# A limit of two gathers under way in the edge stage of a graph network, with a semaphore for each gather

## The chip, the cores and the metric

The kernel runs on one core of one Trainium2 chip. The metric is the device time of the whole program in microseconds, as the median of three runs. The profile is that of one execution.

## What is computed

Four graph layers over 6250 nodes of 128 features and 200,000 edges, each followed by a residual addition and a layer norm. Only the fourth works edge by edge; it is the stage that the change touches:

```python
row, col = (edge_index[0], edge_index[1])
xc = x[row]
xn = x[col]
h = jax.nn.relu(xc @ W1[:d] + xn @ W1[d:] + b1)
mask = jax.nn.sigmoid(h @ W2 + b2)[:, 0]
seg_sum = jax.ops.segment_sum(mask, row, num_segments=n)
w = mask / (seg_sum[row] + 1e-09)
agg = jax.ops.segment_sum(w[:, None] * xn, row, num_segments=n)
...
out_emb = jnp.where((deg > 0)[:, None], 0.5 * x + 0.5 * agg, x)
return jax.nn.relu(out_emb @ Wl + bl)
```

## The kernel before

The program sorts the edges, builds an adjacency matrix, runs the first three layers with it, and then calls `edge_attention` for the fourth. Layer 2 leaves behind, for each node, u = x @ W1[:d] + b1 and v = x @ W1[d:] in SBUF, and writes the pair (v, x) as one row of 256 float32 (1 KB) into a table in HBM, `edge_table`.

`edge_attention` goes over the sorted edges in chunks of 128, one edge to a partition. A step handles three groups of G = 4 chunks. Groups 0 and 1 (`FAR`) have their partner nodes anywhere, so (v, x) of each edge is fetched from the table: one indirect DMA for each chunk, 128 rows of 1 KB, 128 KB in all, issued by GpSimd (line 1671). Group 2 (`NEARBY`) has its partners within two tiles of nodes, and gets them by matrix products. So there are 8 gathers in a step. The steps are unrolled by two (h is 0 or 1 and picks the half of each buffer); two steps run ahead of the loop, and the loop `turns` does the rest. The `got` buffer has a place for each (h, g, k), 16 in all, and one semaphore `s_got[h][g]` counted the four gathers of a group, 16 for each.

Every engine runs its own copy of the step in its own order, tied by semaphores:

- VectorE opens step t by copying the row numbers for step t + 1 (`stage_rows`, line 1726, two copies, one per group), then builds one-hots (line 1733), then takes group 0, 1, 2. For a far group it waits for u's products and for the group's four gathers, and adds the two (line 1767, called z here), makes the scores (line 1777), and between them adds the sums of the step before into the accumulator (line 1751).
- GpSimd waits in step t for the row numbers (`s_rows`) and for the buffer half to be free (`s_agg`), and issues four gathers, then the same for group 1. Its program in this stage is nothing else. Because the row numbers are staged a step early, it works on the gathers of the step that VectorE does next.
- ScalarE makes the sigmoid (line 1865) and scales the one-hots (line 1871). TensorE makes the products (lines 1820 to 1826) and the sums (line 1837).
- SyncE's queue fetches, once in each step, four blocks of 128 KB that are broadcast to all partitions (lines 1685 and 1686) and the plan of a later step.

The order within an engine is the order of the code; no scheduler moves anything.

Of the kernel before, what the change touches and what calls it, by code (L numbers as in the profile page):

```python
# [1593 lines left out]
def edge_attention(nc, m):  # L1594
# [6 lines left out]
    G = 4  # L1601
    FAR, NEARBY, KINDS = (0, 1), 2, (0, 1, 2)
    AW = D + 1
    ROW = 2 * D
    with ExitStack() as ctx:
        sb = lambda n, s, d: ctx.enter_context(nc.sbuf_tensor("ea_" + n, s, d))
        sem = lambda n: nc.alloc_semaphore("ea_" + n)
# [3 lines left out]
        row_s = sb("row_stage", [P, 2, 2, G], I32)  # L1611
        spare = m.x_last[:, :, :].rearrange("p t d -> p (t d)")
        GOT, NEAR = 4 * G * (ROW + 4), G * (D + 4)
        got = spare[:, 0:GOT].rearrange("p (h g k w) -> p h g k w", h=2, g=2, k=G)
# [15 lines left out]
        s_v, s_ones, s_rows, s_near_x, s_add, s_seen, s_seen_sp, s_seen_dve, s_seen_pe, s_read, s_read_pe = (  # L1630
            sem(n) for n in ("v", "ones", "rows", "near_x", "add", "seen", "seen_sp", "seen_dve", "seen_pe", "read", "read_pe"))
        s_hot_t, s_u, s_z, s_dot, s_mask, s_hot, s_hot_m, s_agg = (
            [sem(f"{n}{g}") for g in KINDS] for n in ("hot_t", "u", "z", "dot", "mask", "hot", "hot_m", "agg"))
        s_steps, s_low = ([sem(f"{n}{h}") for h in (0, 1)] for n in ("steps", "low"))
        s_got = [[sem(f"got{h}{g}") for g in FAR] for h in (0, 1)]
        block = ctx.enter_context(nc.Block())

        def load(eng, h, c0, n):


            return nc.values_load_multi_w_load_instructions(steps[0:1, h, c0:c0 + n], engines=(eng.engine,), min_val=0, max_val=SC + G,
                                                            skip_runtime_bounds_check_because="the plan holds tiles and columns")[1]
# [7 lines left out]
        def turns(eng, step, first=(0, 1), after=None):  # L1650


            for t in first:
                step(t, t, 0, t)
            end = trips(eng)
            with eng.Fori(1, end) as i:
                for h in (0, 1):
                    step(i * 2 + h, h, i, 2 + h)
            if after:
                after(end)  # L1660

        @block.gpsimd
        def _(gp):
            def step(t, h, i, seen):
                for g in FAR:
                    gp.wait_ge(s_rows, t * 2 + (g + 1))
                    if seen >= 2:
                        gp.wait_ge(s_agg[g], t - 1)
                    gp.sem_inc(s_seen, 1)
                    for k in range(G):  # L1670
                        nc.gpsimd.indirect_dma_start(got[:, h, g, k, 0:ROW], None, m.table, bass.IndirectOffsetOnAxis(ap=row_s[:, h, g, k:k + 1], axis=0)).then_inc(s_got[h][g], 16)  # L1671
            nc.gpsimd.iota(ramp[:, :, :], pattern=[[1, P], [0, G]], base=0, channel_multiplier=0, allow_small_or_imprecise_dtypes=True).then_inc(s_ones, 1)
            turns(gp, step)

# [35 lines left out]
        def _(dve):  # L1710
# [12 lines left out]
            def stage_rows(base, h):  # L1723
                for g in FAR:
                    c = nc.s_assert_within(base[g], 0, SC, skip_runtime_bounds_check_because="the plan holds columns")
                    nc.vector.tensor_copy(row_s[:, h, g, :], row_of[:, bass.ds(c, G)]).then_inc(s_rows, 1)

            def one_hots(base, t, h, seen):
                for g in KINDS:
                    if seen >= 1:  # L1730
                        dve.wait_ge(s_hot_m[g], t)
                    c = nc.s_assert_within(base[g], 0, SC, skip_runtime_bounds_check_because="the plan holds columns")
                    nc.vector.tensor_tensor(hot[:, h, g, :, :], lo16[:, bass.ds(c, G)].unsqueeze(1).broadcast_to([P, P, G]), ramp[:, :, :], ALU.is_equal).then_inc(s_hot[g], 1)

            def transposed(g, h, t=None):
                flat = lambda x: x.rearrange("p k e -> p (k e)")
                ins = nc.vector.tensor_scalar(flat(hot_t[:, g, :, :]), lo[:, h, g, :], m.row_ids[:, 0:1], None, ALU.is_equal)  # L1737
                if g == NEARBY:
                    for a in (0, 1):
                        ins = nc.vector.tensor_scalar(flat(hot_d[:, a, :, :]), rel[:, h, :], m.row_ids[:, a:a + 1], None, ALU.is_equal)  # L1740
                ins.then_inc(s_hot_t[g], 1)

            def add(t, g, k, tile, home, seen):


                if k == 0:
                    dve.wait_ge(s_agg[g], t)
                if seen >= 2 or g or k:
                    dve.wait_ge(s_add, t * 12 + (g * G + k + 4))
                dst = m.acc[:, bass.ds(tile_at(tile), 1), :].rearrange("p o w -> p (o w)")  # L1750
                ins = nc.vector.tensor_tensor(dst, dst, psa[:, home, k, 0:AW], ALU.add)  # L1751
                ins.then_inc(s_add, 1)

            def step(t, h, i, seen):
                dve.wait_ge(s_steps[1 - h], i * 16 + (16 + 16 * h))
                dve.sem_inc(s_seen_dve, 1)
                v = load(dve, 1 - h, 16, 16)
                dve.sem_inc(s_read, 1)
                base = v[12:15]
                stage_rows(base, 1 - h)  # L1760
                one_hots(base, t, 1 - h, seen)
                for g in KINDS:
                    adds = [lambda k=k: add(t, g, k, v[4 * g + k], (h + 1 + g) % 2, seen) for k in range(G)] if seen >= 1 else [lambda: None] * G
                    dve.wait_ge(s_u[g], t + 1)
                    if g in FAR:
                        dve.wait_ge(s_got[h][g], i * (16 * G) + 16 * G)
                        nc.vector.tensor_tensor(z[:, g, :, :], psz[:, g, :, :], got[:, h, g, :, 0:D], ALU.add).then_inc(s_z[g], 1)
                        adds[0]()
                        dve.wait_ge(s_z[g], t + 1)
                    else:  # L1770
                        adds[0]()
                        dve.wait_ge(s_near_x, t + 1)
                    if seen >= 1:
                        dve.wait_ge(s_mask[g], t)
                    for k in range(G):
                        score = z[:, g, k, :] if g in FAR else psv[:, k, 0, :]
                        ins = nc.vector.scalar_tensor_tensor(z[:, g, k, :], score, 0.0, m.w32[:, :], ALU.max, ALU.mult, accum_out=dot[:, g, k:k + 1])  # L1777
                        if k == G - 1:
                            ins.then_inc(s_dot[g], 1)
                        if k in (0, 2):  # L1780
                            adds[1 + k // 2]()
                    if g == 0:
                        dve.wait_ge(s_low[1 - h], i * 64 + (64 + 64 * h))
                    transposed(g, 1 - h, t)
                    adds[3]()
# [17 lines left out]
            for g in KINDS:  # L1803
                transposed(g, 0)
            turns(dve, step, after=after)

        @block.tensor
# [172 lines left out]
def program(nc, a, out):  # L1980
    with ExitStack() as ctx:
# [43 lines left out]
        m.x_last, m.xs = m.xs, m.x_next  # L2025
        m.acc = m.agg_t[:, 0:NT * (D + 1)].rearrange("p (t w) -> p t w", w=D + 1)
        run(edge_attention)
        m.y = m.x_last
        run(finish, out)
# [19 lines left out]
```

## Time and profile before

| what | value |
|---|---|
| median of 3 runs | 4416.92 us (4416.36 to 4420.0) |
| the profiled execution's own time | 4415.9 us |
| its span, first to last instruction | 4414.2 us |
| gathers, first to last start | 2747.03 to 4304.53 us, 1088 of them |
| busy in the whole span: PE, DVE, ACT, POOL | 3590.0, 3198.8, 2152.1, 1523.3 us |
| mean granted TensorE clock | 0.873 |

Times in the rows are microseconds from the start of the span, durations are in microseconds unless marked ns. The edge stage takes up the last third of the span: 1088 gathers are 136 steps of 8. PE is TensorE, DVE is VectorE, ACT is ScalarE, POOL is GpSimd, SP is SyncE. Behind a row of the timeline stands in brackets how long the engine had been idle and what ended that. The names in the rows are those of memory: `xs` is the space that holds `got`, and `slot_src` the one that holds z. The gathers run on queue q0, SyncE's transfers on q1. The profile shows a gather's instruction on POOL and the packets on the DMA engines, but no time of landing for an indirect DMA.

### The profile page before, as it was taken

How to read it: one execution, taken by the hardware profiler on the slowest of the kernel's cores; microseconds unless marked ns; L12 is line 12 of the kernel's file. 1: busy time of each engine (PE TensorE's matmuls, PEld its weight loads, DVE VectorE, ACT ScalarE, POOL GpSimd, SP SyncE). 2: the span in 40 equal slices, each digit the busy share in tenths (PEclk: the TensorE clock that was granted, in tenths of full speed). 3: DMA queues.
4: the chain of work that ended last, by engine and by line, in shares of the span. 5: the costliest groups of instructions: out<-in, count | busy, mean ns of one | idle time of the engine just before them, and what ended most of it. 6: DMA issues, size and time to landing. Idle time of an engine off the chain costs nothing. (4 is left out here: it accounts for less than half of the span.)

```text
span 4414.2 us, 95769 instructions
## 1 busy us (share of the span) xinstructions
PE 3590.0 (81%) x20539; PEld 2450.7 (56%) x20540; DVE 3198.8 (72%) x13026; ACT 2152.1 (49%) x6722; POOL 1523.3 (35%) x1354
## 2 busy tenths in 40 slices
PE   4867774698888999986997996888888888888884
PEld 2356673333333444433444445777777777778773
DVE  8888887699888888873003005888888888888876
ACT  0067785266677888872003003444444444444444
POOL 0057774100000000001002002776777776767760
PEclk8855555699999999997998998999999999999996
DMA  1001112001111222224884882444444444444451
GB/s 31 1 5 7 7 7 57 17 34 42 67 68 76 93 93 101 93 94 174 302 281 161 305 291 83 136 139 134 139 139 135 139 140 133 139 134 139 139 128 37
DMA packets 223319, 490.20 MB, mean 111 GB/s; under 512 B 51737, under 2 KB 139696, under 8 KB 222880
## 3 DMA queue, kind: packets, MB, share of 16 engines
q1 hardware_dynamic: 156757, 342.16, 22.6%
q0 software_dynamic: 66336, 145.89, 12.0%
q14 instruction: 189, 1.55, 0.1%
q8 instruction: 37, 0.61, 0.1%
HBM read 388.91 MB, written 99.00 MB: 111 GB/s over the span
## 5 line engine op out<-in xcount | busy, mean ns | idle before, releaser
L1671 POOL DMA_INDIRECT xs<-edge_table,ea_row_stage x1088 | 1097.8, 1009 | 472.6 <-issue 307.9
L1837 PE MATMUL ea_psa<-xs,slot_dst 128*128 128x129 f32 x3264 | 459.2, 285 | 241.3 <-DVE agg_t L1751 239.9
L1837 PEld LDWEIGHTS ea_psa<-xs,slot_dst 128*128 128x128 f32 x3264 | 416.3, 195 | 276.2 <-DVE agg_t L1751 267.7
L1226 PE MATMUL a_agg_ps<-a_adj_ring,parts 128*128 128x512 f16 (+1 forms) x2548 | 523.4, 369 | 45.8 <-DMA a_adj_ring<-adjacency 45.8
L1871 ACT ACTIVATE slot_dst<-ea_onehot,ea_mask 128x128 f32<-128x128 f16 x1632 | 535.3, 399 | 13.2
L1025 PE MATMUL ab_agg_ps<-ab_adj_stage,parts 128*128 128x512 f16 x1911 | 529.3, 387 | 0.0
L1751 DVE TENSOR_TENSOR agg_t<-agg_t,ea_psa 128x129 f32 x1632 | 462.8, 284 | 83.1 <-PE ea_psa L1837 67.9
L1865 ACT ACTIVATE ea_mask<-ea_dot,b 128x4 f32<-128x4 f32 x408 | 121.4, 297 | 811.8 <-DVE slot_src L1777 806.2
L450 ACT ACTIVATE dst_step<-iota,dst_low_bias 128x128 f16<-128x128 f16 x1188 | 357.9, 398 | 217.8 <-PEq L470 214.4
L1366 POOL TENSOR_TENSOR parts<-xs,parts 128x896 f16<-128x896 f32 x7 | 13.2, 1883 | 1223.5 <-ACT parts L1360 1223.5
L1098 ACT ACTIVATE ab_src_off<-iota,ab_neg_src 128x128 f16<-128x128 f16 x712 | 282.4, 397 | 299.5 <-PE ab_adj_ps L1046 140.1
L1226 PEld LDWEIGHTS a_agg_ps<-a_adj_ring,parts 128*128 128x128 f16 x2548 | 242.1, 98 | 327.2 <-DMA a_adj_ring<-adjacency 46.4
L993 DVE TENSOR_SCALAR ab_dst_hot_middle<-iota,slot_dst 128x512 f16<-128x512 f16 x1218 | 396.5, 351 | 0.0
L1132 ACT ACTIVATE ab_adj_stage<-ab_adj_ps 128x512 f16<-128x512 f32 x637 | 372.0, 605 | 17.2 <-PE ab_adj_ps L1051 15.4
L1820 PE MATMUL ea_psv<-vx,xs 128*128 x1088 | 361.0, 417 | 0.0
L1046 PE MATMUL ab_adj_ps<-ab_dst_hot_middle,ab_src_hot_middle 128*128 128x512 f16 x1218 | 338.1, 384 | 15.8 <-DVE ab_dst_hot_middle L993 6.1
L1822 PE MATMUL ea_psv<-vx,xs 128*128 x1088 | 349.1, 405 | 0.0
L1025 PEld LDWEIGHTS ab_agg_ps<-ab_adj_stage,parts 128*128 128x128 bf16 x1911 | 190.1, 99 | 228.5 <-issue 18.4
L1826 PE MATMUL ea_psz<-parts,ea_onehot_t 128*128 x2176 | 298.7, 281 | 19.3 <-DVE ea_onehot_t L1737 18.7
L1777 DVE SCALAR_TENSOR_TENSOR slot_src<-slot_src,w 128x128 f32<-128x128 f32 x1088 | 290.2, 285 | 0.1
L1037 PE MATMUL ab_adj_ps<-ab_dst_hot_first,ab_src_hot_first 128*128 128x512 f16 x637 | 218.3, 390 | 83.0 <-DVE ab_dst_hot_first L993 48.4
L425 POOL TENSOR_TENSOR record_rows<-both_parts 128x64 f32<-128x64 f32 x98 | 181.3, 1850 | 295.1 <-ACT both_parts L456 295.0
(379 smaller groups left out, 6694.2 us busy)
## 6 DMA issues: line engine op xcount, KB each, us to landing
a_adj_ring<-adjacency SPq DMA_DIRECT2D x182, 896.0 KB, 4.6
ea_low_rows<-low_rows SPq DMA_DIRECT2D x411, 128.0 KB
adjacency<-ab_adj_stage SPq DMA_DIRECT2D x91, 512.0 KB, 2.6
adjacency<-ab_adj_stage SPq DMA_DIRECT2D x91, 384.0 KB, 2.3
ea_near_rows<-near_rows SPq DMA_DIRECT2D x137, 128.0 KB
xs<-edge_table,ea_row_stage POOLq DMA_INDIRECT x1088
edge_table<-vx SPq DMA_DIRECT2D x12, 512.0 KB, 2.9
out<-vx SPq DMA_DIRECT2D x6, 448.0 KB
```

Source lines behind the costliest of these rows:

```text
L450: ins = nc.scalar.activation(step[:, h, k, :], m.iota128h[:, :], ACT.Sign, bias=m.lo_bias[:, bass.ds(n * K + k, 1)])
L993: return nc.vector.tensor_scalar(dst[:, k, :], m.iota512[:, :], float(t * SPAN), m.slot_dst[:, bass.ds(c, 1)], ALU.add, ALU.is_equal)
L1025: ins = nc.tensor.matmul(agg_ps[:, :], lhs(r, t), stage[:, k, :], start=start and r == 0, stop=stop and r == parts - 1)
L1046: nc.tensor.matmul(ps[:, k, :], src_m[:, k, :], dst_m[:, k, :], start=False, stop=False).then_inc(s_used_m[k], 1)
L1132: nc.scalar.activation(stage[:, k, :], ps[:, k, :], ACT.Copy, accum_out=col(m.out_deg, n * TG + k)).then_inc(s_taken[k], 1)
L1226: ins = nc.tensor.matmul(ps[:, h, 0:width], lhs(r, t), ring[:, g % SLOTS, k * DB:k * DB + width], start=t == 0 and r == 0, stop=t == NT - ...
L1671: nc.gpsimd.indirect_dma_start(got[:, h, g, k, 0:ROW], None, m.table, bass.IndirectOffsetOnAxis(ap=row_s[:, h, g, k:k + 1], axis=0)).then_ ...
L1751: ins = nc.vector.tensor_tensor(dst, dst, psa[:, home, k, 0:AW], ALU.add)
L1820: nc.tensor.matmul(psv[:, k, :, :].rearrange("p c d -> p (c d)"), hot_d[:, 0, k, :], pair(0), start=True, stop=False)
L1822: ins = nc.tensor.matmul(psv[:, k, :, :].rearrange("p c d -> p (c d)"), hot_d[:, 1, k, :], pair(1), start=False, stop=True)
L1837: ins = nc.tensor.matmul(psa[:, home, k, 0:AW], hot_m[:, g, k, :], what, start=True, stop=True)
L1871: ins = nc.scalar.activation(hot_m[:, g, k, :], hot[:, h, g, :, k], ACT.Copy, scale=mask[:, g, k:k + 1])
```

## The change

Ahead of each gather stands a wait, so that at most two are under way: gather k of a group waits for gather k - 2 of the group, and the first two wait for the last two of the group before, back through the step before. For that each gather has a semaphore of its own (16 in place of 4), and VectorE waits for four of them where it waited for one. An increment of `s_seen`, which nobody waits for, stands between each wait and its gather. In the loop GpSimd has a few register instructions more, for the values that are waited for. No instruction changes its place.

```diff
-        s_got = [[sem(f"got{h}{g}") for g in FAR] for h in (0, 1)]
+        s_got = [[[sem(f"got{h}{g}{k}") for k in range(G)] for g in FAR] for h in (0, 1)]
...
                     for k in range(G):
-                        nc.gpsimd.indirect_dma_start(got[:, h, g, k, 0:ROW], None, m.table, bass.IndirectOffsetOnAxis(ap=row_s[:, h, g, k:k + 1], axis=0)).then_inc(s_got[h][g], 16)
+                        if k >= 2:
+                            gp.wait_ge(s_got[h][g][k - 2], i * 16 + 16)
+                        elif g:
+                            gp.wait_ge(s_got[h][0][G - 2 + k], i * 16 + 16)
+                        elif h:
+                            gp.wait_ge(s_got[0][1][G - 2 + k], i * 16 + 16)
+                        elif seen >= 2:
+                            gp.wait_ge(s_got[1][1][G - 2 + k], i * 16)
+                        gp.sem_inc(s_seen, 1)
+                        nc.gpsimd.indirect_dma_start(got[:, h, g, k, 0:ROW], None, m.table, bass.IndirectOffsetOnAxis(ap=row_s[:, h, g, k:k + 1], axis=0)).then_inc(s_got[h][g][k], 16)
...
                     if g in FAR:
-                        dve.wait_ge(s_got[h][g], i * (16 * G) + 16 * G)
+                        for k in range(G):
+                            dve.wait_ge(s_got[h][g][k], i * 16 + 16)
                         nc.vector.tensor_tensor(z[:, g, :, :], psz[:, g, :, :], got[:, h, g, :, 0:D], ALU.add).then_inc(s_z[g], 1)
```

## Rows read from the trace of the kernel before

**Rows 1.** The page, costliest groups: the gathers (count, busy, mean ns, idle before)
```profile
L1671 POOL DMA_INDIRECT xs<-edge_table,ea_row_stage x1088 | 1097.8, 1009 | 472.6 <-issue 307.9
```

**Rows 2.** Busy time by stretch, edge stage: PE, PEld, DVE, ACT, POOL, clock, DMA share, GB/s
```profile
2747.00:4305.00 1558.00, 1319.26 (x8624) 1216.07 (x8624) 1314.14 (x6456) 719.30 (x2150) 1097.08 (x1088) 0.94 0.46 137
```

**Rows 3.** Waits in the edge stage: us in total, times, longest
```profile
POOL xs L1671 <- issue: 307.5, 954, 2.0
POOL xs L1671 <- DVE ea_row_stage L1726: 152.7, 131, 4.9
DVE slot_src L1767 <- DMA xs<-edge_table,ea_row_stage: 24.1, 12, 5.6
```

**Rows 4.** Timeline of POOL, from 3519 on: start, duration, what, idle before it
```profile
3519.11 0.95 POOL L1671 DMA_INDIRECT xs<-edge_table,ea_row_stage  x1 [0.30 <-issue]
...
3523.63 1.08 POOL L1671 DMA_INDIRECT xs<-edge_table,ea_row_stage  x1 [0.86 <-DVE ea_row_stage L1726]
3525.02 0.95 POOL L1671 DMA_INDIRECT xs<-edge_table,ea_row_stage  x1 [0.30 <-issue]
...
3534.95 0.95 POOL L1671 DMA_INDIRECT xs<-edge_table,ea_row_stage  x1 [1.12 <-DVE ea_row_stage L1726]
```

**Rows 5.** Timeline of DVE, the same step: row copies and z of group 1
```profile
3522.54 0.29 DVE L1726 COPY ea_row_stage<-slot_dst 128x4 int32 x2
...
3526.49 0.68 DVE L1767 TENSOR_TENSOR slot_src<-ea_psz,xs 128x512 f32<-128x512 f32 x1
...
3533.96 0.29 DVE L1726 COPY ea_row_stage<-slot_dst 128x4 int32 x2 [0.37 <-issue]
```

**Rows 6.** Timeline of POOL, first step: the first and the eighth gather
```profile
2747.03 1.19 POOL L1671 DMA_INDIRECT xs<-edge_table,ea_row_stage  x1 [11.71 <-DVE ea_row_stage L1726]
...
2756.57 0.95 POOL L1671 DMA_INDIRECT xs<-edge_table,ea_row_stage  x1 [0.31 <-issue]
```

**Rows 7.** Timeline of DVE, first step: z that waits for the eighth gather
```profile
2759.35 0.69 DVE L1767 TENSOR_TENSOR slot_src<-ea_psz,xs 128x512 f32<-128x512 f32 x1 [1.25 <-DMA xs<-edge_table,ea_row_stage]
```

**Rows 8.** Groups by line, edge stage: the row copies (count, busy, mean ns)
```profile
L1726 DVE COPY ea_row_stage<-slot_dst 128x4 int32 x270 | 39.4, 180 | 26.8 <-issue 26.0
```

**Rows 9.** Busy time by stretch after the first gather, which is alone (columns of rows 2)
```profile
2748.50:2749.00 0.50, 0.50 (x4) 0.50 (x4) 0.50 (x2) 0.00 (x0) 0.48 (x1) 0.50 0.20 41
2749.00:2749.50 0.50, 0.50 (x5) 0.50 (x3) 0.50 (x4) 0.00 (x0) 0.50 (x1) 0.50 0.67 221
2749.50:2750.00 0.50, 0.50 (x4) 0.50 (x4) 0.50 (x2) 0.00 (x0) 0.23 (x1) 0.50 0.01 0
```

**Rows 10.** Busy time by stretch after the gather of 3519.11 (columns of rows 2)
```profile
3520.50:3520.75 0.25, 0.00 (x0) 0.00 (x0) 0.25 (x3) 0.00 (x0) 0.25 (x1) 1.00 0.00 0
3520.75:3521.25 0.50, 0.00 (x0) 0.00 (x0) 0.50 (x4) 0.11 (x1) 0.50 (x1) 1.00 0.77 238
3521.25:3521.75 0.50, 0.00 (x0) 0.00 (x0) 0.50 (x2) 0.47 (x2) 0.20 (x2) 1.00 0.07 25
```

**Rows 11.** DMA queues, 3524.25 to 3527.25: packets, MB, share (no other queue moved)
```profile
q1 hardware_dynamic: 365, 0.34, 74.1%
```

**Rows 12.** DMA queues, 3527.25 to 3528.5, gathers' queue
```profile
q0 software_dynamic: 47, 0.15, 42.3%
```

**Rows 13.** DMA queues, 3528.5 to 3529.0, gathers' queue
```profile
q0 software_dynamic: 40, 0.12, 63.5%
```

**Rows 14.** Timeline of POOL and of SP's queue, the burst at 3626
```profile
3625.22 1.39 SPq L1685 DMA_DIRECT2D ea_low_rows<-low_rows  x3
...
3625.95 0.95 POOL L1671 DMA_INDIRECT xs<-edge_table,ea_row_stage  x1 [1.11 <-DVE ea_row_stage L1726]
...
3627.20 1.02 POOL L1671 DMA_INDIRECT xs<-edge_table,ea_row_stage  x1 [0.31 <-issue]
```

**Rows 15.** DMA queues, 3626 to 3629.75, gathers' queue
```profile
q0 software_dynamic: 71, 0.18, 15.1%
```

**Rows 16.** DMA queues, 3629.75 to 3630.5, gathers' queue
```profile
q0 software_dynamic: 47, 0.12, 42.3%
```

**Rows 17.** Busy time by stretch, TensorE at its lower clock (columns of rows 2)
```profile
4296.00:4297.00 1.00, 1.00 (x5) 0.91 (x4) 0.96 (x3) 0.00 (x0) 0.69 (x2) 0.50 0.85 78
```

## The prediction

> **What bounds the kernel now.** I read the page's costliest groups first: the gathers are the largest group of instructions, 1088 at a mean of 1009 ns [rows 1]. The reader should see that they are GpSimd's whole program in this stage and that almost all of its idle time is the short "issue" gap. Then the busy time by stretch: the edge stage runs from 2747 to 4305, 1558 us, which is 136 steps of 11.45 us. In it VectorE is busy 1314 us (9.66 a step), TensorE 1319 us (9.70 a step) and GpSimd 1097 us (8.07 a step) [rows 2].
>
> No engine is full, so the waits come next. A gather is preceded by a gap of 0.3 us when nothing holds it (307.5 us over 954 gathers), and once in a step GpSimd waits for VectorE's row copy (152.7 us over 131). VectorE waited for gathers in only 12 places, 24.1 us in all [rows 3]. So the present pace is set by VectorE together with TensorE and ScalarE, and the gathers keep up, with little room: a gather costs 1.009 + 0.3 = 1.31 us, eight are 10.5 us, and the step is 11.45. The timelines of one step show this: the gather of 3525.02 stands 1.39 us behind the one of 3523.63, the first gathers of two steps stand at 3523.63 and 3534.95 [rows 4], and the row copies that release them at 3522.54 and 3533.96, 11.42 us apart [rows 5].
>
> **The number that the change turns on** is the latency of a gather, from the start of its instruction to its semaphore. At a pace of one in about 1.3 us a latency of 2.6 us or more means that over two are under way before, and that the new wait will hold. The profile has no landing time for an indirect DMA, so I take it from three other places.
>
> First, a waiter. The eighth gather of the first step starts at 2756.57 and has no broadcast traffic beside it [rows 6]; VectorE, which was idle for it, starts z at 2759.35 [rows 7]. That is 2.78 us for a gather whose instruction took 0.95. Second, the packets. The first gather of all is alone: it starts at 2747.03 with an instruction of 1.19 us, so it ends at 2748.22, and its packets run from about 2748.85 to 2749.5 [rows 6, 9], that is 0.6 to 1.3 us after the instruction's end. The gather of 3519.11 ends at 3520.06 and has its packets from 3520.75 to about 3521.3 [rows 4, 10], 0.7 to 1.3 us after its end, though others were issued right before and behind it. So a gather's own latency in quiet doesn't depend on how many stand behind it, and holding gathers back won't make it shorter. With the mean instruction of 1.009 in place of 0.95 it is 2.84 us; I take 2.80 for the semaphore itself, since 2759.35 has VectorE's start in it (0.04 is my allowance).
>
> Third, the burst. Once in a step SyncE's four broadcasts come in. From 3524.25 to 3527.25 only they moved data [rows 11], although the gather of 3523.63 was due at 3525.4. A gather is 131 KB. From 3527.25 to 3528.5 gathers moved 0.15 MB [rows 12], so that one ended near 3528.35, and by 3529.0 another 0.12 MB had come [rows 13], so the gather of 3525.02 ended near 3528.95. In quiet their data would have ended 2.3 to 2.4 us after their starts, at 3526.05 and 3527.3. The delays are 2.3 and 1.65 us. At the burst of 3625.22 the same working for the gathers of 3625.95 and 3627.20 [rows 14] gives ends near 3629.55 and 3630.4 [rows 15, 16] against 3628.25 and 3629.55: 1.3 and 0.85 us. (Of the 0.18 MB in rows 15 some 0.02 belong to the gather before.)
>
> The Trainium skill's page "DMA: Bandwidth & Descriptors", section "Anatomy of one DMA — SWDGE (gpsimd) path", gives 2.0 us plus bytes over 436 GB/s, an estimate of 2.30 us for 128 KB. The 2.78 us here is more. By the page's figure the sum below would come out 4 x 0.5 = 2.0 us a step lower, at about 4760 us.
>
> **The change, part by part.** *The wait.* Gather n now starts when n - 2 has landed, plus what GpSimd needs to get from a released wait to its instruction. That price is in the trace: the first copy of 3533.96 takes 0.18 us [rows 8], so it ends at 3534.14, and the gather starts at 3534.95 [rows 4, 5]: 0.81 us. At the 131 waits of this kind [rows 3] it is 0.80 to 0.91. Its lower bound is the 0.30 us gap of a gather with nothing to wait for [rows 3]. I take 0.80, because the new wait has the same form: a wait, an increment, a gather. One link is thus 2.80 + 0.80 = 3.60 us, and two links run side by side, so in quiet a gather starts each 1.80 us, against 1.31 that GpSimd needs and 1.43 that the step allows (11.45 / 8). Each of the two chains has four links in a step: 14.4 us. The burst adds its delay once to each chain; the mean of the four delays above is 1.5, I take 1.6. The step becomes 16.0 us.
>
> *Who is behind the wait.* On GpSimd only gathers are. VectorE waits for z of group 1 until the eighth gather lands, and with it the whole step of VectorE, TensorE and ScalarE. They can't become the longer chain: from z of group 1 to the next row copy VectorE takes 3533.96 - 3526.49 = 7.5 us [rows 5], and those copies feed gathers that are due only a whole step, 16 us, after the present ones. Nor does the freeing of the buffer half hold: it asks for sums of two steps before. The pace is then that of the gathers alone.
>
> *The rest.* The increments are sequencer work in the wait's shadow; if the wait were already met they'd stand in the 0.30 us gap, where the two waits and the increment at each group's head stand now without making it longer. The register instructions the same. VectorE's three more waits lie in its new idle time; uncovered they could cost some 0.05 us each, 6 in a step, 0.3 us. At the end of the stage z of the last step follows its gather sooner, since VectorE is no longer behind: some 6 us less. GpSimd's rare longer gaps (2.0 us the longest [rows 3], once in 13 steps) may now hide in waits, up to 16 us in all; I leave them in.
>
> Sum: 136 x (16.0 - 11.45) = 619 us, less 6: 613. On the profiled execution's own 4415.9 that is 5029; the median of the runs is 1 us higher: **5030 us**.
>
> **The bounds.** Link from 2.78 + 0.30 = 3.08 to 3.04 + 0.90 = 3.94 (an instruction of 1.2 us, and the late form of the release); burst delay from 0.85 to 2.3. All low: 12.3 + 0.85 = 13.2 a step, 4650 us. All high: 15.8 + 2.3 = 18.1, 5315 us. Not all will stand at one end together; the forecast's own range is 4720 to 5240.
>
> **The rivals.** *No change, the landing comes before GpSimd asks.* If the semaphore rose about 2.5 us after the start and a released wait cost nothing over the 0.30 gap, a gather would still start each 1.31 to 1.4 us, the burst's delay would be made good in GpSimd's slack, and the time would stay at 4417. It decides at a link of 2 x 1.43 = 2.87 us with no burst. For it speaks only that the wait's price on a DMA's semaphore isn't shown; against it the 2.78 us, which already fill it alone, and the delays of up to 2.3 us. Chance 0.04.
>
> *Faster, by calmer queues.* With two gathers at most behind it, SyncE's burst would end earlier, and gathers would never be late in a heap. All that VectorE loses to gathers today is 24.1 us [rows 3], so 4393 us would be the best. It needs a link under 2.87 too. Chance 0.02.
>
> *The latency falls when fewer are under way.* The same page of the Trainium skill, section "Latency and other measured facts", says that a lighter load on HBM makes the fixed cost of a DMA smaller. As a mechanism here: the packets would start earlier behind the instruction, the link at its lower bound of 3.08 us and a burst of 0.85, 13.2 us a step, 4650 us. The first gather, alone, and the one of 3519.11 speak against it, since both have their packets 0.6 to 1.3 us after the instruction's end [rows 9, 10]. Chance 0.06.
>
> *TensorE falls to its lower clock.* It will idle some 6 us in each step in place of under 2, and after idle stretches the granted clock has been 0.50, which is 1.2 GHz, with TensorE full [rows 17]. Were it so for the whole step, its 9.7 us would be 19.4 and it would set the pace: 136 x 7.95 more, 5490 us. But with a step of 16 us it would be at work nearly all the time at that clock, which brings the clock back, and a few microseconds at 1.2 GHz disappear in its slack. Chance 0.04.
>
> **How the numbers follow.** The forecast has 0.84. The predicted time is its own, 5030. The range should leave out no more than 2 in 10: 4700 to 5260 takes in the forecast's range with a little of both neighbours. About 0.2% is what a measurement of this kernel can tell from no change. Faster 0.02, within it 0.04, slower 0.94.
>
> **What would show it.** In the new profile gathers start in a rhythm of about 1.8 us, with idle gaps of about 0.8 us on average that a DMA ended; POOL's busy time is unchanged at about 1098 us while the stage is 2180 us long; VectorE waits 4 to 5 us a step at z of group 1 for the gathers; the row copy no longer holds GpSimd. If GpSimd's gaps stay at 0.3 us, the landing is earlier than I hold. If they are there but the step is under 14 us, the release price of 0.80 was too high; if over 17.5, the burst hits both chains harder than the two examples. A TensorE at 0.5 clock and full would show the last rival.

## The result and the profile after

The median went from 4416.64 us to 4978.28 us (8 runs each, taken together): a ratio of 1.127, 95% interval 1.126 to 1.128, slower by 562 us. The profiled execution took 4982.0 us, with a span of 4980.1, against 4415.9 before: 566 us more.

The page's row of the gathers in the kernel after, and the busy time of its edge stage (columns of [rows 2]):

```profile
L1680 POOL DMA_INDIRECT xs<-edge_table,ea_row_stage x1088 | 1058.4, 973 | 1080.9 <-DMA xs<-edge_table,ea_row_stage 835.6
```

```profile
2750.00:4880.00 2130.00, 1515.08 (x8680) 1375.90 (x8680) 1332.05 (x6494) 717.44 (x2166) 1058.38 (x1088) 0.86 0.34 100
```

Set against [rows 1, 2]: GpSimd's busy time is even a little less (1058 for 1097 us), while its idle time before gathers rose from 473 to 1081 us, and most of that was ended by a gather's landing. VectorE's and ScalarE's busy times are nearly the same (1332 and 717 us for 1314 and 719), and the whole program moves the same bytes; only the stage is longer, 2130 us for 1558. The waits in the edge stage (us in total, times, longest) answer to [rows 3]:

```profile
POOL xs L1680 <- DMA xs<-edge_table,ea_row_stage: 835.6, 591, 4.5
...
DVE slot_src L1777 <- DMA xs<-edge_table,ea_row_stage: 591.4, 144, 9.0
...
POOL xs L1680 <- issue: 233.6, 496, 4.7
...
POOL xs L1680 <- DVE ea_row_stage L1735: 11.8, 1, 11.8
```

The wait for VectorE's row copy, 131 times a step's end before, is there once, at the start. VectorE's wait for gathers went from 24 to 591 us, 4.3 us a step: 136 of its 144 waits are at z of group 1 (580 us), the other 8 at z of group 0. The bound has moved from VectorE and its partners to the chain of gathers. Since each gather now has a semaphore of its own, the profile can also tell a gather's time from issue to landing, which it could not before:

```profile
DMA to landing us min/median/max: 2.6/2.8/7.7
```

The rhythm is seen in GpSimd's timeline (start, duration, what, idle before it), beside [rows 4]:

```profile
3553.08 0.95 POOL L1680 DMA_INDIRECT xs<-edge_table,ea_row_stage  x1 [1.25 <-DMA xs<-edge_table,ea_row_stage]
3554.36 0.94 POOL L1680 DMA_INDIRECT xs<-edge_table,ea_row_stage  x1 [0.33 <-issue]
3557.45 0.95 POOL L1680 DMA_INDIRECT xs<-edge_table,ea_row_stage  x1 [2.15 <-DMA xs<-edge_table,ea_row_stage]
3559.16 0.94 POOL L1680 DMA_INDIRECT xs<-edge_table,ea_row_stage  x1 [0.77 <-DMA xs<-edge_table,ea_row_stage]
3560.95 0.94 POOL L1680 DMA_INDIRECT xs<-edge_table,ea_row_stage  x1 [0.84 <-DMA xs<-edge_table,ea_row_stage]
3562.64 1.02 POOL L1680 DMA_INDIRECT xs<-edge_table,ea_row_stage  x1 [0.75 <-DMA xs<-edge_table,ea_row_stage]
3564.40 0.94 POOL L1680 DMA_INDIRECT xs<-edge_table,ea_row_stage  x1 [0.73 <-DMA xs<-edge_table,ea_row_stage]
```

Read every second row: 3557.45 to 3560.95 is 3.50 us, 3559.16 to 3562.64 is 3.48. I call this the link: from the start of a gather to the start of the one two places on, which waits for it. These two are quiet, with no burst in them. Across the burst, 3553.08 to 3557.45 is 4.37 and 3554.36 to 3559.16 is 4.80. VectorE in the same step (answers to [rows 5]):

```profile
3552.60 0.23 DVE L1735 COPY ea_row_stage<-slot_dst 128x4 int32 x2
3553.80 0.68 DVE L1777 TENSOR_TENSOR slot_src<-ea_psz,xs 128x512 f32<-128x512 f32 x1
3560.30 0.69 DVE L1777 TENSOR_TENSOR slot_src<-ea_psz,xs 128x512 f32<-128x512 f32 x1 [3.74 <-DMA xs<-edge_table,ea_row_stage]
```

z of group 0 doesn't wait, z of group 1 waits 3.74 us for the eighth gather.

From the starts of all gathers of the timeline (steps 2 to 134) I worked out the link, start to start of the gather two places on, for each place in the step:

```text
place in the step     0     1     2     3     4     5     6     7
median link, us     3.50  3.50  3.60  3.51  3.57  4.80  4.61  3.50
```

Six places are quiet, two take the burst, one in each chain. The two chains (even and odd places) add up to 15.28 and 15.31 us. Gathers don't stand evenly, though. Of the 1088 gaps before them only 591 were ended by a landing; 22% are no longer than 0.35 us, since the second gather of a pair often finds its wait met once GpSimd is free for it.

### The profile page after: what moved, and what is told of

It reads as the page before. It is cut to its first block and busy times, and to the rows that moved or that the text cites. A ratio compares the mean times of both kernels' runs of the same rounds, so it can differ in the third digit from the quotient of the medians.

```text
span 4980.1 us, 97330 instructions
## 1 busy us (share of the span) xinstructions
PE 3777.6 (76%) x20539; PEld 2604.3 (52%) x20540; DVE 3207.9 (64%) x13026; ACT 2144.2 (43%) x6722; POOL 1484.2 (30%) x1354
## 3 DMA queue, kind: packets, MB, share of 16 engines
q0 software_dynamic: 66336, 145.89, 10.4%
## 5 line engine op out<-in xcount | busy, mean ns | idle before, releaser
L1680 POOL DMA_INDIRECT xs<-edge_table,ea_row_stage x1088 | 1058.4, 973 | 1080.9 <-DMA xs<-edge_table,ea_row_stage 835.6
L1847 PE MATMUL ea_psa<-xs,slot_dst 128*128 128x129 f32 x3264 | 562.9, 326 | 612.7 <-DVE agg_t L1760 611.4
L1847 PEld LDWEIGHTS ea_psa<-xs,slot_dst 128*128 128x128 f32 x3264 | 496.2, 228 | 678.3 <-DVE agg_t L1760 669.9
L1777 DVE TENSOR_TENSOR slot_src<-ea_psz,xs 128x512 f32<-128x512 f32 x272 | 187.2, 688 | 591.4 <-DMA xs<-edge_table,ea_row_stage 591.4
L1830 PE MATMUL ea_psv<-vx,xs 128*128 x1088 | 370.4, 426 | 0.3 <-DVE xs L1749 0.3
L1836 PE MATMUL ea_psz<-parts,ea_onehot_t 128*128 x2176 | 350.5, 314 | 23.6 <-DVE ea_onehot_t L1746 20.6
L1832 PE MATMUL ea_psv<-vx,xs 128*128 x1088 | 351.5, 407 | 0.0
L1836 PEld LDWEIGHTS ea_psz<-parts,ea_onehot_t 128*128 128x128 f32 x2176 | 321.9, 227 | 29.1 <-issue 26.4
```

What stands on the lines that cost most here:

```text
L1830: nc.tensor.matmul(psv[:, k, :, :].rearrange("p c d -> p (c d)"), hot_d[:, 0, k, :], pair(0), start=True, stop=False)
L1832: ins = nc.tensor.matmul(psv[:, k, :, :].rearrange("p c d -> p (c d)"), hot_d[:, 1, k, :], pair(1), start=False, stop=True)
L1836: ins = nc.tensor.matmul(psz[:, g, k, :], hot_t[:, g, k, :], of(m.u, tile_at(tiles[k])), start=True, stop=True)
L1847: ins = nc.tensor.matmul(psa[:, home, k, 0:AW], hot_m[:, g, k, :], what, start=True, stop=True)
```

## The experiments

All compare with the kernel before on the same chip; differences in microseconds are against its median there (4408 to 4413 us). In every limit the three lines of the wait are written for n gathers back.

**One under way.**

```diff
-                        if k >= 2:
-                            gp.wait_ge(s_got[h][g][k - 2], i * 16 + 16)
...
+                        p = g * G + k - 1
+                        at = p % (2 * G)
+                        if p >= 0:
+                            gp.wait_ge(s_got[h][at // G][at % G], i * 16 + 16)
+                        elif h:
+                            gp.wait_ge(s_got[0][at // G][at % G], i * 16 + 16)
+                        elif seen >= 2:
+                            gp.wait_ge(s_got[1][at // G][at % G], i * 16)
```

> One gather under way in place of two, the waits otherwise of the same form. Theory (a gather's own latency plus the release sets the pace, and does not depend on how many are under way): one chain of eight links of 3.5 us, the quiet link of the changed kernel, and one burst delay of 1.3 to 2.3, so 29.3 to 30.3 us a step in place of 15.6, 6850 to 6980 us in all. Rival A (the latency falls when fewer are under way): links of 3.1 or less, below 6480 us. Rival B (the waits cost GpSimd time of their own, whatever they wait for): no change against the changed kernel, 4980 us.

Measured: 6888.7 us (two runs) against 4408.1, ratio 1.563 (1.560 to 1.566). GpSimd's timeline:

```profile
3507.11 0.94 POOL L1680 DMA_INDIRECT xs<-edge_table,ea_row_stage  x1 [2.64 <-DMA xs<-edge_table,ea_row_stage]
3510.63 0.95 POOL L1680 DMA_INDIRECT xs<-edge_table,ea_row_stage  x1 [2.58 <-DMA xs<-edge_table,ea_row_stage]
3514.17 0.94 POOL L1680 DMA_INDIRECT xs<-edge_table,ea_row_stage  x1 [2.59 <-DMA xs<-edge_table,ea_row_stage]
3517.63 0.94 POOL L1680 DMA_INDIRECT xs<-edge_table,ea_row_stage  x1 [2.52 <-DMA xs<-edge_table,ea_row_stage]
```

The link is 3.46 to 3.54 us, the same as with two under way; the median of seven places in the step is 3.48 to 3.51 and that of the eighth, the burst's, 4.79. The step's median is 29.4 us. So a gather's latency doesn't fall when fewer are under way (rival A), and the cost isn't that of the waits themselves (rival B). One chain of eight links in place of two chains of four: the same numbers explain both.

**Three under way** (the same edit with 3 for 1).

> Three under way, all waits as in the changed kernel, each one gather further back. Theory: three chains of links of 3.5 us allow a gather each 1.17 us, under the 1.25 to 1.31 that GpSimd takes for one, so only the burst can hold: 4415 to 4450 us. Rival B (the waits themselves cost): near 4980 us. Rival C (the time goes with the depth in proportion, 1/2 to 1/3, with no threshold): half way, about 4600 to 4800 us.

Measured: 4478.7 us, ratio 1.0161 (1.0144 to 1.0178), 71 us more. That is near the threshold, as the theory has it, but over its upper end of 4450. GpSimd's idle time by what ended it:

```profile
  DMA xs<-edge_table,ea_row_stage: 276.9, 277
  issue: 261.2, 786
  DVE ea_row_stage L1735: 19.3, 25
```

A third of the idle time that two under way gave is still there, 277 us. Rival C's proportion is out, the threshold is real, but it is not sharp. The theory's error is in what the burst may cost. GpSimd needs 0.999 + 0.30 = 1.30 us for a gather of its own, 10.4 us for eight, so a step of 11.45 us has only 1.05 us to spare, and a burst stops the chains for longer than that. The rows show one such stop, behind a gather that had to wait for nothing:

```profile
3508.30 0.95 POOL L1680 DMA_INDIRECT xs<-edge_table,ea_row_stage  x1 [0.30 <-issue]
3511.03 0.94 POOL L1680 DMA_INDIRECT xs<-edge_table,ea_row_stage  x1 [1.78 <-DMA xs<-edge_table,ea_row_stage]
```

The 277 gaps that a landing ended have, over the 0.30 us of any gap, 194 us together, 1.4 us a step. With the 10.4 that is 11.8, and the median step is 11.84 us.

**Three under way without the burst.** The loop's broadcasts go to 16 partitions.

```diff
-            def fetch_rows(slot, h):
+            def fetch_rows(slot, h, to=P):
...
-                    sp.dma_start(lo[:, h, g, :], m.low_rows[bass.ds(c, G), :].rearrange("(o a) b -> o (a b)", o=1).broadcast_to([P, G * P])).then_inc(s_low[h], 16)
+                    sp.dma_start(lo[0:to, h, g, :], m.low_rows[bass.ds(c, G), :].rearrange("(o a) b -> o (a b)", o=1).broadcast_to([to, G * P])).then_inc(s_low[h], 16)
...
-                fetch_rows(1 - h, 1 - h)
+                fetch_rows(1 - h, 1 - h, P if seen < 2 else 16)
```

> Three under way and the broadcasts cut to 16 partitions from the third step on (the rest of those rows stays old). With three under way and the full burst the time was 1.6% above the kernel before. Theory F (that 1.6% is the burst's delay, which three chains with almost no slack can't make good): back to the time of the kernel before with the same cut, 4395 to 4425 us. Theory G (three chains are too few by themselves, the link being longer at that depth): still above 4450 us.

Measured: 4403.4 us against 4412.5, ratio 0.9981 (0.9971 to 0.9991). The whole 1.6% is gone: it was the burst, of which an eighth of the bytes is left here. GpSimd's idle time by what ended it:

```profile
  issue: 306.3, 942
  DVE ea_row_stage L1735: 91.9, 56
  DMA xs<-edge_table,ea_row_stage: 82.8, 90
```

VectorE's row copy is a releaser again, 56 times. In quiet, three chains give a gather each 3.5 / 3 = 1.17 us, less than the 1.25 that GpSimd takes, so the wait is mostly met: a landing ended 90 of the 1088 gaps, against 277 with the whole burst.

**Four under way** (the same edit with 4).

> Four under way, the burst whole. Theory: four chains with links of 3.5 to 3.8 us ask for a gather each 0.9 us and leave some 0.3 us a gather to make good the burst: 4405 to 4425 us, no difference to before. If the burst held even here, 4430 us and more.

Measured: 4415.0 against 4412.5 us, ratio 1.0005 (0.9995 to 1.0015): no difference. VectorE's waits for gathers are those of the kernel before, but for a tenth of a microsecond (24.1 us there, [rows 3]):

```profile
DVE slot_src L1777 <- DMA xs<-edge_table,ea_row_stage: 24.0, 12, 5.6
```

**Eight under way** (the same edit with 8): the same number of waits, increments and register instructions. Of the waits two held GpSimd, for 0.6 us in all.

> Eight under way, the same number of waits, increments and register instructions as in the changed kernel, but each wait is for a gather of the step before that has long landed. Theory: 4410 to 4425 us, the time before the change. Rival B (the waits, increments or register instructions cost by themselves): well over 4450 us.

Measured: 4407.0 against 4408.1 us, ratio 0.9998 (0.9988 to 1.0007). That is 3 us under the expected range, which had been set from the 4417 us measured before the change; against the kernel before on its own chip there is no difference. The added instructions cost nothing; the 562 us are all waiting.

**The semaphores alone**: the increment and waits on GpSimd taken out, 16 semaphores and VectorE's four waits kept.

> The second part of the change alone: 16 semaphores in place of 4, VectorE waits for four of them ahead of z, GpSimd has no new wait. Theory: the three more waits are met when VectorE comes, 0 to 0.3 us a step, 4415 to 4455 us. If they cost more than 0.05 us each the time is above that.

Measured: 4402.0 against 4408.1 us, ratio 0.9989 (0.9979 to 0.9998). This is 13 us under the expected range, again set from those 4417 us, and 6 us under the kernel before on its own chip. VectorE's three more waits cost nothing; if anything it is 0.1% faster, too little to build on. This kernel also gives what the kernel before could not, the landing with nothing held back; the second row is that of eight under way:

```profile
DMA to landing us min/median/max: 2.6/3.0/10.3
DMA to landing us min/median/max: 2.6/2.8/10.4
```

The median is 3.0 us here, 2.8 with eight and with two under way, 2.7 with one: it hardly depends on the depth. The longest landings do, 10.4 us with eight and 7.7 with two.

**Two under way without the burst** (the broadcast edit above on the changed kernel).

> The changed kernel with the burst taken away: from the third step on SyncE's four broadcasts go to 16 partitions in place of 128, an eighth of the packets; the one-hots of the other partitions are then made from old rows, so this part of the sums is left wrong. Theory (the burst delays each of the two chains once a step, by 1.3 us): the links at two places of a step fall from 4.8 to 3.5 us, the step from 15.6 to 14.3 us, 4790 to 4810 us in all. Rival D (the longer link at these two places comes from the head of a group or the loop's own instructions, not from the burst): 4970 to 4980 us.

Measured: 4821.2 against 4410.1 us, ratio 1.0935 (1.0917 to 1.0953). It adds 411 us where the changed kernel adds 562, so the burst's part is some 150 us, 1.1 us a step. The links of the two burst places fell from 4.80 and 4.61 us to 3.59 and 3.53, the step's median from 15.4 to 14.2 us. The time is 11 us over the expected range; the place and the cause are as expected, and rival D falls.

```profile
DMA to landing us min/median/max: 2.6/2.7/4.4
```

The median landing is 2.7 us, against 2.8 with the burst, and the longest 4.4 against 7.7.

**The kernel before without the burst.**

> The same edit in the kernel before (broadcasts to 16 partitions from the third step on, the rest of the rows old). Theory: there the gathers' delay is made good in GpSimd's slack and VectorE sets the pace, so 4395 to 4417 us, at most the 24 us that VectorE waited for gathers. Rival: the broadcasts bound the step before too, and it gains 100 us or more.

Measured: 4398.6 against 4410.1 us, ratio 0.9974 (0.9963 to 0.9986). The same broadcasts that cost some 150 us with two gathers under way cost 11 us before.

**Gathers of half the bytes**, two under way.

```diff
-                        nc.gpsimd.indirect_dma_start(got[:, h, g, k, 0:ROW], None, m.table, ...
+                        nc.gpsimd.indirect_dma_start(got[:, h, g, k, 0:D], None, m.table.rearrange("n (a d) -> (n a) d", a=2), ...
...
-            ch(nc.vector.tensor_scalar(row_of, ai, float(NP - 1), None, ALU.min))
+            ch(nc.vector.tensor_scalar(row_of, ai, float(NP - 1), 2.0, ALU.min, ALU.mult))
```

> The changed kernel with gathers of half the bytes: 128 rows of 512 B (v alone, from the table seen as 128 columns with doubled row numbers; x stays at 1 and the sums are those of ones). Theory (a link is nearly all fixed: descriptors, first byte, receipt, release; the bytes take about 0.4 us of all 16 engines): links fall by about 0.2 us, the step by 0.9 us, 4830 to 4880 us. Rival E (the gathers are bound by the bytes they move): links fall by a quarter or more, the step to 12 us, under 4500 us.

Measured: 4858.2 against 4412.5 us, ratio 1.101 (1.099 to 1.103), so 446 us more than before where the full rows cost 562. The links of the six quiet places fell to 3.26 to 3.36 us, the landing to a median of 2.5:

```profile
DMA to landing us min/median/max: 2.4/2.5/5.4
```

Half the bytes take 0.2 to 0.3 us of 3.5, so if the time goes with the bytes, all of them take some 0.5 (an estimate). What is left, about 3 us, doesn't depend on the bytes. Whether it depends on the number of rows, 128 in both, was not tested.

## Why the prediction was right, point by point

**The mechanism** came out as forecast: two chains of four links a step, GpSimd's pace that of the landings, VectorE waiting for gathers at z of group 1 (580 of the 591 us), no one else on the path. VectorE also waits for ScalarE, 157 us in place of 107, but that lies between its z and its row copies, and those held GpSimd only once. The prediction said 4 to 5 us a step for that wait; it is 4.3. It also said that the row copy would no longer hold GpSimd. The runs with one, three, four and eight under way move the time to 6889, 4479, 4415 and 4407 us. Link over depth gives the first and the last two; the second lies 29 us over its range, and needs GpSimd's own pace and the burst besides.

**The link** was put at 3.60 us and is 3.50 in quiet, at two of the six places 3.57 and 3.60. Landing measured 2.8 against the 2.80 of the sum, and the release was put at 0.80. Taken from 2.7 to 2.8 (the landing without the burst, and with it) it is 0.7 to 0.8. This term, four links, was 0.2 to 0.4 us a step too high: the median step without the burst is 14.2 us, four times 3.50 is 14.0, and the prediction had 14.4. That is 27 to 54 us.

**The burst** was put at 1.6 us in each chain and is 4.80 - 3.50 = 1.3 in the one and 4.61 - 3.50 = 1.1 in the other. Removing it gave back 1.1 us a step. This term was 0.3 to 0.5 us a step too high, 41 to 68 us. I had its delays from two bursts of the kernel before, in one of which up to four gathers had started and not landed. That a shorter line makes the delay shorter isn't shown: at a depth of one it is 1.3 us, as in the longer of the two at a depth of two.

**What went the other way** were GpSimd's rare long gaps. I left them in as they were, as up to 16 us, and thought they might hide. They grew. Of the kernel after:

```profile
3542.57 0.95 POOL L1680 DMA_INDIRECT xs<-edge_table,ea_row_stage  x1 [4.74 <-issue]
```

There are ten, 98 gathers apart, of 3.1 to 4.7 us, and the steps with them last some 2.3 us longer than the median (16.1 to 18.5 for 15.4), 23 us in all; before they were ten of 1.9 to 2.0 us, 104 apart. That and the scatter of the burst, with a handful of slow steps at the very end (16.5 to 19.6 us), make up the mean step of 15.65 us where the median links give 15.3.

**The sum**: 136 x 16.0 was forecast and 136 x 15.65 came, 48 us less. Part of the nearness is luck. With the measured links the same sum gives 136 x (15.3 - 11.45) - 6 = 518 us, 44 less than the 562 measured: the two terms that were too high made good what the sum left out, the long gaps and the scatter. The end of the stage, from the last gather to the span's end, was forecast 6 us shorter and is: 109.7 us before, 103.3 after.

**The signs.** The step of 15.65 us lies between the 14 and 17.5 that were to tell a wrong release price or a harder burst. GpSimd's gaps are 0.99 us on average where 0.8 was forecast, a gather starts each 1.96 us where 1.8 was, and only 591 of the gaps were ended by a landing. The prediction's working was for a quiet, even rhythm; the gathers come in pairs instead, and each chain still has its four links. Two readings of the prediction are off and change nothing in its sum. "Almost all" of GpSimd's idle time was said to be the "issue" gap; it is 307.9 of 472.6 us [rows 1], two thirds. And 11.45 / 4 is 2.86, not 2.87.

**The rivals.** No change: it needed a link of 2.86 us; the link is 3.50. Faster by calmer queues: taking seven eighths of the burst's bytes from the kernel before gave 0.26%, so there was hardly more than that to win. Latency that falls with fewer under way: refuted by the link at a depth of one, the same as at two. TensorE at its lower clock: the mean granted clock of the stage fell from 0.94 to 0.86, and it does fall within a step. Busy time by stretch in the kernel after (columns of [rows 2]):

```profile
3559.00:3560.00 1.00, 1.00 (x10) 0.83 (x8) 0.00 (x0) 0.00 (x0) 0.84 (x1) 1.00 0.41 131
3560.00:3561.00 1.00, 0.02 (x1) 0.00 (x0) 0.70 (x2) 0.00 (x0) 0.16 (x2) 1.00 0.21 49
3561.00:3562.00 1.00, 0.00 (x0) 0.00 (x0) 1.00 (x9) 0.00 (x0) 0.89 (x1) 1.00 0.22 82
3562.00:3563.00 1.00, 0.00 (x0) 0.00 (x0) 1.00 (x7) 0.49 (x2) 0.36 (x1) 0.75 0.34 94
3563.00:3564.00 1.00, 0.90 (x4) 0.90 (x5) 0.33 (x2) 1.00 (x4) 0.67 (x1) 0.50 0.10 37
```

In a stretch of 3 us in which TensorE idles, while VectorE works behind z of group 1, the clock goes from 1.00 to 0.50, from 2.4 to 1.2 GHz. TensorE's busy time in the stage rose from 1319 to 1515 us, 1.4 us a step, and this lies in the slack, as forecast: VectorE's waits for TensorE's sums fell from 67.9 to 0.8 us.

**The Trainium skill's** fixed cost of 2.0 us and 436 GB/s ("DMA: Bandwidth & Descriptors", "Anatomy of one DMA — SWDGE (gpsimd) path") would give 2.30 us for 128 KB and 2.15 for 64 KB, an estimate. Measured from the start of the issuing instruction it is 2.7 to 2.8 and 2.5. The trace agrees in the shape, nearly all fixed; the level is higher by 0.35 to 0.5.

## What to carry to other kernels

In this kernel a limit on the transfers under way was free as long as depth times the issuing engine's time for one transfer was clearly more than latency plus release (4 x 1.25 = 5.0 us against 3.5). With two under way, 2.5 us against 3.5, each transfer took (latency + release) / depth = 1.75 us in quiet. Both terms can be read before the change, the latency from a consumer that waited, and the release from a wait of the issuing engine on another one. Leave one transfer more than the bare number: three, 3.75 us against 3.5, was free without the burst of another queue and cost 71 us with it, because the issuing engine alone took 10.4 of the step's 11.45 us. A semaphore for each transfer cost nothing here, and can be had without the limit.

## What the runs showed of the hardware that was not expected

- A gather's latency in quiet is the same with one and with two under way: links of 3.50 us at both. With three, without the burst, the median landing is 2.9 us. The burst adds 1.3 us at a depth of one (4.79 against 3.50), 1.1 to 1.3 at two.
- Bytes hardly count: 64 KB for 128 KB in 128 rows took the median landing from 2.8 to 2.5 us.
- GpSimd has a long gap at regular distances. In the kernel before it comes every 104 gathers, with one and two under way every 98. This doesn't go with the waits: the kernel with 16 semaphores and no wait on GpSimd has it at gathers 113, 505 and 897, four times 98 apart, and so has the one with eight under way. The gap is longer when fewer gathers are under way: 1.7 to 2.0 us without a limit, with four and with eight, 3.1 to 4.7 at two, and at one 4.9 to 6.7 where the usual gap is 2.6. What causes it was not tested and stays open.
